# A graph network on one core: third slot of messages and one-hots in layer 0, node steps and count adds moved by half a quad, and a later schedule in layers 1 to 3

**Profile.** The page is one execution under the profiler, slowest core; times in us unless marked ns, Lnnn a source line. Parts: engine busy times, 40 slices in busy tenths (PEclk is TensorE's granted clock), DMA queues, the critical chain, the costliest instruction groups (busy, mean ns, idle before and its releaser), DMA issues. The chain is left out here.

```text
span 3904.9 us, 51950 instructions
## 1 busy us (share of the span) xinstructions
PE 3191.3 (82%) x17101; PEld 2457.8 (63%) x17101; DVE 1926.9 (49%) x4709; ACT 820.9 (21%) x1761; POOL 2807.7 (72%) x2819
## 2 busy tenths in 40 slices
PE   5599989989889985888888867888887678888886
PEld 4588878878778873555655645556555455565654
DVE  7788888888888883322222223222222333232324
ACT  1144444444444431200000011100000111000000
POOL 3377777777777755777777757777777577777774
PEclk6599999999999997999999979999999899999998
DMA  3355655556556544544555445545454465555553
GB/s 120 101 151 151 165 162 163 163 163 165 162 159 167 159 131 144 173 148 147 152 155 152 139 138 173 150 142 160 146 153 144 127 184 162 153 157 156 165 154 109
DMA packets 327112, 591.86 MB, mean 152 GB/s; under 512 B 62187, under 2 KB 234362, under 8 KB 326842
## 3 DMA queue, kind: packets, MB, share of 16 engines
q0 software_dynamic: 132192, 362.95, 33.6%
q1 hardware_dynamic: 191133, 223.06, 18.1%
q10 hardware_dynamic: 3517, 2.48, 0.2%
HBM read 531.72 MB, written 56.54 MB: 151 GB/s over the span
## 5 line engine op out<-in xcount | busy, mean ns | idle before, releaser
L1358 POOL DMA_INDIRECT frows<-table_h,src_idx x1776 | 1789.9, 1008 | 638.7 <-issue 531.1
L1827 PE MATMUL bank<-frows,fhot 128*128 128x256 f32 x3552 | 937.1, 411 | 435.6 <-DMA frows<-table_h,src_idx 434.1
L1827 PEld LDWEIGHTS bank<-frows,fhot 128*128 128x128 f32 x3552 | 693.0, 203 | 622.2 <-issue 512.5
L1358 POOL DMA_INDIRECT rows_arena<-table_scaled_x,src_idx x782 | 776.8, 993 | 301.3 <-issue 295.8
L1580 DVE TENSOR_TENSOR fhot<-iota_w,dst_local 128x512 f32<-128x512 f32 x444 | 306.1, 690 | 1033.6 <-PE bank L1827 1027.2
L1867 PE MATMUL bank<-fcounts,rows_arena 128*128 128x456 bf16 x3528 | 765.4, 363 | 16.1 <-DVEq L1671 16.1
L1808 PE MATMUL bank<-rel_pairs,ftype_hot 125*128 125x258 f32 x4688 | 658.9, 295 | 40.0 <-ACT ftype_hot L1485 39.8
L1808 PEld LDWEIGHTS bank<-rel_pairs,ftype_hot 125*128 125x128 f32 x4688 | 607.7, 195 | 52.5 <-issue 41.0
L1867 PEld LDWEIGHTS bank<-fcounts,rows_arena 128*128 128x128 bf16 x3528 | 352.3, 100 | 353.0 <-issue 46.4
L1827 PE MATMUL bank<-rows_arena 128*128 128x258 f32 x1564 | 373.3, 380 | 0.1
L1827 PEld LDWEIGHTS bank<-rows_arena 128*128 128x128 f32 x1564 | 283.4, 190 | 34.2 <-DVE rows_arena L1580 0.3
(11 more groups left out here) (173 smaller groups left out, 2572.8 us busy)
## 6 DMA issues: line engine op xcount, KB each, us to landing
fcounts<-edge_counts SPq DMA_DIRECT2D x144, 456.0 KB, 4.0
rows_arena<-in_edge_type_dram SPq DMA_DIRECT2D x195, 187.5 KB
frows<-table_h,src_idx POOLq DMA_INDIRECT x1776, 2.8
rows_arena<-table_h SPq DMA_DIRECT2D x48, 384.0 KB, 3.5
type_idx<-table_h SPq DMA_DIRECT2D x144, 128.0 KB, 3.9
rows_arena<-table_scaled_x,src_idx POOLq DMA_INDIRECT x782
table_h<-work SPq DMA_DIRECT2D x96, 128.0 KB, 3.7
edge_counts<-fcount SPq DMA_DIRECT2D x12, 950.0 KB, 4.2
```

Source lines behind the costliest of these rows:

```text
L1358: pool.indirect_dma_start(out=rows[:, g % ring, c, :], out_offset=None, in_=table[:, :], in_offset=bass.IndirectOffsetOnAxis(ap=src_idx[:, ...
L1827: last = pe.matmul(seg_bank[w % 2][:, 0:sum_cols], hot[:, g % 2, c, :], data[:, c, 0:sum_cols], start=(g % GW == 0 and c == 0), stop=(g == ...
```

**Starting point.**

| | us |
|---|---|
| median of 3 runs (3890.75 to 3893.89) | 3893.68 |
| profiled execution, its own time | 3906.69 |
| its span | 3904.9 |
| PE busy / DVE busy / ACT busy / POOL busy | 3191.3 / 1926.9 / 820.9 / 2807.7 |
| idle of POOL before the gathers of layers 1 to 3, of it "issue" | 638.7, 531.1 |
| mean granted TensorE clock (share of full speed) | 0.926 |

**Reference program.**

```python
# layer 0 (the clifford linear maps are 256x256 matrices)
m = clifford_linear(h[src] * relation[edge_type], msg_w, msg_b) * gate * norm
h_out = clifford_linear(h + segment_sum(m, dst), upd_w, upd_b)
x = layernorm(x + h_out)
# layers 1 to 3 (1: W1l, W1r; 2 and 3: W2l, W2r; relu after 1 and 2)
mean = segment_sum(h[src], dst) / maximum(deg, 1)
h = mean @ Wl.T + bl + h @ Wr.T
...
x = layernorm(x + out)
```

**Patch.** There are two parts. In layer 0 `msg` and `hot` get three slots in place of two; VectorE takes two messages of a quad first, and the count adds, the node steps `degrees`, `give` and `take` come later in the slot; `turn` goes from the end of slot `start + 1` to the first half of slot `start + 2`, and ScalarE's copy behind it goes along. In layers 1 to 3 there are four slots of one-hots (in the place of the relation table, which is only used in layer 0), windows are transposed three slots after their last quad instead of one, blocks start at least two slots apart instead of one, `z_turn` comes three slots ahead of a block instead of one with three buffers for its rows, and a dense add comes a slot later, with two slots without dense units behind each of the first three.

```diff
+MSGS = 3
...
-                  "msg": 2 * GC * (D + 2), "hot": 2 * GC * WIDE, ...
+                  "msg": MSGS * GC * (D + 2), "hot": MSGS * GC * WIDE, ...
...
-            unit_slot = [3 + u * (groups - 3 - EARLY) // units for u in range(units)]
+            unit_slot = [3 + u * (groups - 3 - EARLY - 2 * (WD - 1)) // units + 2 * (u // NB) for u in range(units)]
...
-            TURN = 2 if first else 1
+            TURN = 2 if first else 3
+            HOTS = MSGS if first else 4
...
-            ready = [max(last_quad(last_window[b]) + TURN + 1 ..., added_slot[last_dense[b]] + 1 ...) for b in range(NB)]
+            ready = [max(last_quad(last_window[b]) + TURN + 1 ..., added_slot[last_dense[b]] + 2 ...) for b in range(NB)]
...
-                start.append(max([ready[b]] + ([start[j - 1] + (3 if first else 1)] if j else []) +
+                start.append(max([ready[b]] + ([start[j - 1] + (3 if first else 2)] if j else []) +
...
+            def z_at(slot):
+                return [j for j in range(NB) if max(0, start[j] - 3) == slot]
...
-                    HB = 2
+                    HB = 3
...
-                                    if max(0, start[j] - 3) == s:
+                                    if max(0, start[j] - 5) == s:
                                         load_h(j)
...
-                            for w in turned_at(slot + 1):
+                            for w in [w for w in range(windows) if last_quad(w) + first == slot]:
...
# ScalarE: copy of vT from the end of slot start + 1 to the beginning of slot start + 2;
# z_turn and its copy: at(s, -1) becomes z_at(s)
# VectorE, layer 0
+                                if s < NG:
+                                    message(s, 0)
+                                    message(s, 1)
                                 for b in at(s, 1):
                                     degrees(b)
                                 for b in at(s, 3):
                                     give(b)
-                                if s < NG:
-                                    message(s, 0)
                                 for i in counts_at(s - 1):
                                     count_add(i, 0)
                                 if s < NG:
-                                    message(s, 1)
+                                    message(s, 2)
                                 for i in counts_at(s - 1):
                                     count_add(i, 1)
-                                if s < NG:
-                                    message(s, 2)
                                 for i in counts_at(s + 1):
                                     count_hots(i)
-                                for b in at(s, 1):
-                                    take(b)
                                 if s < NG:
                                     message(s, 3)
                                     window_hots(s)
+                                for b in at(s, 1):
+                                    take(b)
...
# VectorE, layers 1 to 3
-                                if s + 1 < groups:
-                                    window_hots(s + 1)
+                                if s + HOTS - 1 < groups:
+                                    window_hots(s + HOTS - 1)
...
-                                if s in added_slot:
-                                    add_dense(added_slot.index(s))
+                                if s - 1 in added_slot:
+                                    add_dense(added_slot.index(s - 1))
...
# TensorE, layer 0: between relation(s, 0) and relation(s, 1)
+                                for b in at(s, 2):
+                                    turn(b)
...
                                     picked = b + 1
-                                for b in at(s, 1):
-                                    turn(b)
                                 for b in at(s, 2):
                                     update(b)
```

More of the change, by code:

```diff
@@ L147, in gnn_program @@
         fast_w = {"rows": RING0 * GC * TW, "rel_rows": RING0 * max(map(len, POOL_REL)) * RW,
-                  "msg": 2 * GC * (D + 2), "hot": 2 * GC * WIDE, "types_i": TYPES * made_w, "types_h": made_w,
+                  "msg": MSGS * GC * (D + 2), "hot": MSGS * GC * WIDE, "types_i": TYPES * made_w, "types_h": made_w,
                   "type_off": ACT_KK * made_w // 2, "vec": 2 * D, "vT": 2 * D, "work": WORK0 * D,
@@ L187, in gnn_program @@
         ctx.enter_context(pass0)
-        rel_pairs = sb("rel_pairs", [RP, RK, 2, RW], F32R, pass0)
+        rel_pairs_all = sb("rel_pairs", [P, RK, 2, RW], F32R, pass0)
+        rel_pairs = rel_pairs_all[0:RP, :, :, :]
         type_id = sb("type_id", [RP, RK], F32, pass0)
@@ L1218, in one_round_layer @@
                                        first_dst_at_least(G0 + SG * DW * w) < P * (b + 1)], default=-1))
-            ready = [max(last_quad(last_window[b]) + TURN + 1 if last_window[b] >= 0 else 0, added_slot[last_dense[b]] + 1 if last_dense[b] >= 0 else 0) for b in range(NB)]
+            ready = [max(last_quad(last_window[b]) + TURN + 1 if last_window[b] >= 0 else 0, added_slot[last_dense[b]] + 2 if last_dense[b] >= 0 else 0) for b in range(NB)]
             order = sorted(range(NB), key=lambda b: (ready[b], b))
@@ L1286, in one_round_layer @@
                                 .rearrange("p (r c f) -> p r c f", r=ring, c=max(map(len, POOL_REL))))
-                    msg = lent_rows("msg", P, fast_w).rearrange("p (r c f) -> p r c f", r=2, c=GC)
-                    hot = lent_rows("hot", P, fast_w).rearrange("p (r c w) -> p r c w", r=2, c=GC)
+                    msg = lent_rows("msg", P, fast_w).rearrange("p (r c f) -> p r c f", r=MSGS, c=GC)
+                    hot = lent_rows("hot", P, fast_w).rearrange("p (r c w) -> p r c w", r=MSGS, c=GC)
                     types_i = lent_rows("types_i", RP, fast_w).bitcast(I32).rearrange("p (r e) -> p r e", r=TYPES)
@@ L1308, in one_round_layer @@
                     rows = sb(f"frows{k}", [P, ring, GC, width], F32, tmp)
-                    hot = sb(f"fhot{k}", [P, 2, GC, WIDE], F32, tmp)
+                    hot = (rel_pairs_all[:, :, :, :].rearrange("p k a f -> p (k a f)")[:, 0:HOTS * GC * WIDE]
+                           .rearrange("p (r c w) -> p r c w", r=HOTS, c=GC))
                     Wr, bl = ("W1r", "b1l") if k == 1 else ("W2r", "b2l")
-                    HB = 2
+                    HB = 3
                     w_l = sb(f"fw_l{k}", [P, DH, D], F32, tmp)
@@ L1498, in _ @@
                             if first:
+                                for b in at(s, 2):
+                                    act.wait_ge(s_vT, b + 1)
+                                    if b >= 2:
+                                        act.wait_ge(s_o, b - 1)
+                                    act.copy(vT[:, b % 2, :], vec_bank).then_inc(s_vT_cp, 1)
                                 for b in at(s, 1):
@@ L1518, in _ @@
                                         act.copy(parts[:, b:b + n, 1, :], half).then_inc(s_part2, 1)
-                                for j in at(s, -1):
+                                for j in z_at(s):
                                     act.wait_ge(s_hT, j + 1)
@@ L1577, in window_hots @@
                         def window_hots(g):
-                            if g >= 2:
-                                dve.wait_ge(s_seg, g - 1)
-                            dve.tensor_tensor(hot[:, g % 2, :, :],
+                            if g >= HOTS:
+                                dve.wait_ge(s_seg, g - HOTS + 1)
+                            dve.tensor_tensor(hot[:, g % HOTS, :, :],
                                               iota_w[:, :].unsqueeze(1).to_broadcast([P, GC, WIDE]),
@@ L1590, in message @@
                                 dve.wait_ge(s_rows[g % ring], rows_full(g))
-                                if g >= 2:
-                                    dve.wait_ge(s_seg, g - 1)
+                                if g >= MSGS:
+                                    dve.wait_ge(s_seg, g - MSGS + 1)
                             if c in pool_rel(g):
@@ L1598, in message @@
                                 relation = relation_bank[r % 3][:, 0:D + 1]
-                            dve.tensor_tensor(msg[:, g % 2, c, 0:D + 1], relation,
+                            dve.tensor_tensor(msg[:, g % MSGS, c, 0:D + 1], relation,
                                               rows[:, g % ring, c, 0:D + 1], ALU.mult).then_inc(s_msg, 1)
@@ L1739, in _ @@
                         else:
-                            window_hots(0)
+                            for g in range(min(HOTS - 1, groups)):
+                                window_hots(g)
                         windows_now = [0]
@@ L1824, in sums @@
                                 pe.wait_ge(s_rows[g % ring], rows_full(g))
-                            data = msg[:, g % 2] if first else rows[:, g % ring]
+                            data = msg[:, g % MSGS] if first else rows[:, g % ring]
                             for c in range(n):
```

(2 more changed lines are left out.)

**Effect.** Run time went up by 1.0%.

The changed kernel takes 3930.56 us (median of 6 runs, 3925.84 to 3937.77); the kernel before, run beside it, takes 3892.22 us. The ratio is 1.0103 with a 95% interval of 1.009 to 1.0116: 38 us, or 1.0%, slower.

A forecast was written before the change was run, and what follows sets the result against it. The prediction took GpSimd's gathers to bound the kernel: 3893.7 - 3 (layer 0) - 7 (steady waits in layers 1 to 3) + 14.7 (later ends) = 3898.4, about 3899 us, with 8 chances in 10 for 3882 to 3914 us.

The forecast's parts named there:

- GpSimd sets the pace: Middle of layer 0: gathers account for 800.8 of 800 us of issue time, so TensorE's 77.2 us wait hides behind them.
- The gathers neither get fewer nor shorter: Layer 0: a third slot and new order shorten TensorE's wait but leave the gathers alone, so only 3 us gained.
- A gain of 7 us from waits in the steady part of layers 1 to 3: Layers 1 to 3: GpSimd's waits for TensorE, 2.1 us in 400, make about 12 us, of which 7 are won.
- 14.7 us for five more blocks at the ends: Ends of layers 1 to 3: five more blocks start after the last sums, 2.93 us each, 14.7 us lost.
- The way to slower that was named: Layer ends: clock falls, products take twice their time, a block costs 4.9 us, no steady wait won back: 3918 us.

**Why the prediction was wrong.**

The forecast was 3899 us, no change beyond 0.2%; measured were 3930.56 us, 38 us more than before. The main cause is a pair of costs of nearly one size, each 14 to 19 us: the new order on VectorE makes gathers of layer 0 longer, and the new schedule ends layers 1 to 3 later. With the order put back alone the kernel took 3911.96 us, with the ends put back alone 3911.71 us, with both 3897.36 us, against 3892.37 us before.

- **GpSimd sets the pace: right.** Its gathers and the gaps between them fill 801.8 of 800 us in layer 0 after the change too, and what TensorE gained at the count products (77.2 to 67.6 us of waiting in that stretch) bought nothing.
- **"The gathers neither get fewer nor shorter", with a gain of 3 us for layer 0: this step failed.** The forecast looked for VectorE's hold on GpSimd in the idle time before the gathers (3.4 us in 800) and took the gathers' own time as fixed; the hold sits inside that time. The number of gathers is fixed, their price is not. A gather takes 0.95 us, unless it starts while VectorE runs an instruction that reads two SBUF tensors (or one of a few that read one, such as one-hots made from a 16-bit tensor); then it ends 0.82 us after the end of that instruction. The mean of 993 ns in the middle of layer 0 before, above the 0.95 us that most single gathers took, already held such waits. The new order put the window one-hots (0.69 us long), message 0 (a product of two SBUF tensors) and one add of the node step more often over a gather's start: 267 gathers of layer 0 took over 1 us instead of 196, and all of them together 983.5 us instead of 968.9, which is 14.6 us more where 3 us less were forecast. With VectorE's order alone put back they took 965.0 us. The Trainium skill states this for the ports (SBUF — State Buffer, Who interferes with whom): a VectorE instruction with two SBUF inputs contends with a GpSimd instruction that reads SBUF (here the gather, which reads its row numbers `src_idx`), and the second to issue blocks until the first is done. The trace agrees: of the gathers of layer 0 that start well inside the window one-hots (0.1 us or more after their start, 0.15 us or more before their end) 66 of 66 took over 1 us, of those inside a message with a PSUM operand none of 78.
- **A gain of 7 us from waits in the steady part of layers 1 to 3: it did not exist.** The forecast scaled 2.1 us of GpSimd's waits for TensorE to some 12 us. The waits of GpSimd, before, show what they were (us in total, times, longest):

```profile
POOL frows L1358 <- issue: 531.1, 1741, 0.3
...
POOL frows L1358 <- PE bank L1827: 9.8, 32, 0.3
```

  Each of the 32 is 0.3 us long, as is each of the 1,741 gaps with no releaser. It is the ordinary gap between two gathers, to which the profile put TensorE's name. The 3.4 us of waits for VectorE in layer 0 are of the same kind (18 of 0.3 us in the whole layer).
- **14.7 us for five more blocks at the ends, 2.93 us each: right in mechanism, with some luck in the size.** Six blocks followed the last sums of layers 1 and 2 instead of four, and six instead of five in layer 3. The ends grew from 26.0, 26.3 and 35.5 us to 31.3, 31.5 and 38.0, 13.0 us in all; the end of layer 0 added 0.9. A block takes 3.21 us there, not 2.93, so five would be 16.1 us; but the last sums were done 0.7 to 1.6 us sooner after the last gather than before.
- **The way to slower that was named, a falling clock in the ends with 4.9 us a block, did not come.** The blocks came 3.21 us apart, as before, at a granted clock of 1.00 of full speed (layer 1, 2286 to 2302 us). The time left the range for a reason that was not among those given.

What was not separated: which of the moves within VectorE's slot counts most (by the long gathers, the window one-hots with 8.1 us more and message 0 with 6.7). Why the collisions fall the same way quad after quad was argued only: both engines repeat every 6.5 us and VectorE waits for the gathers' rows, so an instruction keeps much of its place against the gathers' starts. Of the 5 us that were left with both put back, half may be a wait of the last block of layer 3 for its rows of `h` (2.56 us in that run's trace, none in the kernel before); the rest is open. The gathers of layers 1 to 3 took 1795.0 us for 1789.9; since they took 1788.5 in the run with only layer 0's order put back, whose layers 1 to 3 are those of the changed kernel, a difference of this size cannot be told from what one execution differs from another.

**What to carry to other kernels.**

Where GpSimd's gathers set the pace, the mean of one gather against its undisturbed time (here 1.01 against 0.95 us) shows what VectorE costs it, and a reordering of VectorE can move the end of the kernel even if VectorE itself has time to spare. Long VectorE instructions with two SBUF operands are the ones to cut into pieces, to feed from PSUM or to keep off the starts of gathers. Only the first was tried: the 512-column one-hots cut in four took the changed kernel from 3930.56 to 3861.27 us, 31 us below the kernel before. Before a small wait in a profile is scaled up, its count and longest case should be read, and a schedule that is made looser for the middle of a layer should be drained as tightly as before at its end.

**What the runs showed of the hardware that was not expected.**

A gather waits for one VectorE instruction and not for a row of them: with the 512-column one-hots (0.69 us) cut in four that follow each other at once, gathers in layers 1 to 3 went from 1011 to 969 ns in the mean. Of these gathers 184 started well inside a short one-hots instruction that another followed at once, and all 184 ended 0.82 us after the end of the first, so GpSimd gets in between two of them. The wait is at the gather's start only: all 78 gathers of the changed kernel that had begun up to 0.3 us before the one-hots took 0.95 us. From this timeline of layer 1, after:

```profile
2100.26 0.95 POOL L1366 DMA_INDIRECT frows<-table_h,src_idx  x1 [0.30 <-issue]
2100.67 0.69 DVE L1588 TENSOR_TENSOR rel_pairs<-iota_w,dst_local 128x512 fp32r<-128x512 f32 x1 [0.34 <-PE bank L1835]
...
2105.12 0.69 DVE L1588 TENSOR_TENSOR rel_pairs<-iota_w,dst_local 128x512 fp32r<-128x512 f32 x1 [1.40 <-PE bank L1835]
2105.26 1.38 POOL L1366 DMA_INDIRECT frows<-table_h,src_idx  x1 [0.30 <-issue]
```

The first gather was under way when the one-hots began and took 0.95 us. The second began 0.14 us into them and took 1.38 us, to 0.83 us after their end at 2105.81. In both kernels about half of the 444 one-hots of layers 1 to 3 hold up a gather (some 225 before, 240 after), for 80.7 and 89.2 us; the kernel before paid this cost all along.
